# A convolution, attention and FFN block: a new order of the first slots and of the tail, and the way between two convolutions through DRAM

**Profile.** How to read it: one execution, slowest core, us unless ns; L and a number is a source line. 1 busy time by engine, 2 the same in 40 slices (tenths; PEclk the granted TensorE clock), 3 DMA queues, 4 the chain that set the end, 5 groups by cost and what they waited for, 6 DMA issues and landing times.

```text
span 188.5 us, 6709 instructions
## 1 busy us (share of the span) xinstructions
PE 163.7 (87%) x2840; PEld 79.9 (42%) x2840; DVE 102.0 (54%) x237; ACT 88.3 (47%) x183; POOL 63.9 (34%) x91
## 2 busy tenths in 40 slices
PE   6967959999999999999968899997939998799294
PEld 3311415454548465653737537644306441112141
DVE  1186323576766797987997988629151510013113
ACT  2055852868583846658553366252241354112112
POOL 3000205234463323629449268033073370300000
PEclk9999996999999999999996999999996999669969
DMA  5999998250000000000431412312334414433533
GB/s 149 291 301 233 214 220 165 69 96 2 3 3 3 3 3 3 3 3 3 98 69 32 97 39 62 79 30 72 70 97 96 111 42 98 102 93 82 161 129 111
DMA packets 17005, 16.68 MB, mean 89 GB/s; under 512 B 2128, under 2 KB 16720, under 8 KB 16848
## 3 DMA queue, kind: packets, MB, share of 16 engines
q1 hardware_dynamic: 16544, 15.74, 35.2%
q10 hardware_dynamic: 432, 0.52, 1.1%
HBM read 8.13 MB, written 2.10 MB: 54 GB/s over the span
## 4 chain that ended last, share of the span: by engine, by line
PE 34%; issue 18%; SPq 12%; POOL 11%; DVE 10%; ACT 6%; DMA 5%; POOLq 0%; DVEq 0%; ACTq 0%
SPq L307 12%; PE ps L648 9%; PE ps L674 4%; DMA wts<-in_weights 4%; PE ps L668 3%; POOL k L355 3%; DVE k L1025 3%; POOL y L374 3%; PE ps L755 3%; PE ps L717 2%; PE ps L732 2%; POOL qt L368 2%; PE ps L841 2%; DVE q L1032 1%; PE ps L797 1%
## 5 line engine op out<-in xcount | busy, mean ns | idle before, releaser
L648 PE MATMUL ps<-xc,dwf 96*32 96x480 f32 (+3 forms) x408 | 47.0, 601 | 5.8 <-DMA xc<-x 5.8
L648 PEld LDWEIGHTS ps<-xc,dwf 96*32 96x32 f32 x408 | 12.7, 118 | 33.0 <-issue 22.9
L368 POOL TENSOR_TENSOR qt<-q 128x512 f32<-128x512 f32 x8 | 10.3, 1286 | 36.2 <-ACT q L465 36.2
L431 ACT ACTIVATE hid<-ps,wts 128x512 f32<-128x512 f32 x28 | 17.7, 681 | 6.2 <-PE ps L668 6.2
L424 ACT ACTIVATE x<-ps,wts 128x512 f32<-128x512 f32 x15 | 10.2, 682 | 22.1 <-PE ps L648 22.1
L1095 DVE TENSOR_SCALAR x<-ps,bsum 128x512 f32<-128x512 f32 x7 | 5.2, 749 | 27.7 <-PE ps L674 27.7
L668 PE MATMUL ps<-x,w1s 64*128 64x512 f32 x60 | 16.9, 640 | 2.5 <-ACT x L424 2.2
L674 PE MATMUL ps<-hid,w2s 128*64 128x512 f32 x60 | 18.6, 667 | 0.1
L355 POOL TENSOR_TENSOR k<-k 128x640 f32<-128x640 f32 x8 | 12.3, 1539 | 13.8 <-ACT k L453 13.8
L717 PE MATMUL ps<-x,wts 64*64 64x512 f32 x32 | 10.0, 700 | 6.0 <-issue 2.3
L384 POOL TENSOR_TENSOR x<-xw,x 128x196 f32<-128x196 f32 x16 | 9.3, 601 | 17.3 <-ACT xw L525 10.9
(11 more groups left out here) (133 smaller groups left out, 278.3 us busy)
## 6 DMA issues: line engine op xcount, KB each, us to landing
xc<-in_x SPq DMA_DIRECT2D x16, 240.0 KB, 10.0
xc<-x SPq DMA_DIRECT2D x64, 60.0 KB, 2.0
xc<-in_x SPq DMA_DIRECT2D x8, 256.0 KB, 9.6
xc<-x SPq DMA_DIRECT2D x32, 64.0 KB, 2.0
out<-x SPq DMA_DIRECT2D x7, 256.0 KB, 2.5
tab<-in_tables SPq DMA_DIRECT2D x1, 1024.0 KB, 11.4
wts<-in_weights SPq DMA_DIRECT2D x1, 644.0 KB, 7.4
tap<-in_taps ACTq DMA_DIRECT2D x1, 210.0 KB, 4.0
```

The lines of the kernel that those rows point to most:

```text
L368: eng.tensor_tensor(qt[:, g % QB, 0:GC], q2[:, g % 2, 0:GC], q1[:, :], ALU.mult).then_inc(qt_ready, 1)
L431: eng.activation(hid[:, m % 2, a, :], bank(P_H + a), ACT.Relu, bias=ww(f"fb1_{m // NG}")).then_inc(h_ready[a], 1)
L648: last = eng.matmul(out_ps[32 * q:32 * q + 32, :, :, to], dwf[:, s, q % 2, i, :], src[:, :, :, of], start=(i == 0), stop=False, skip_group ...
```

**Timings so far.**

| what | before |
|---|---|
| time, median of three runs | 189.38 us |
| the profiled execution's own time | 190.28 us |
| its span, first to last instruction | 188.5 us |
| TensorE busy | 163.7 us (87%) |
| VectorE, ScalarE, GpSimd busy | 102.0, 88.3, 63.9 us |
| mean granted TensorE clock | 0.946 |
| TensorE busy from 20 to 30 us, and from 130 to 140 us | 7.67 and 6.91 of 10 us |
| TensorE begins the last projection and the last convolution at | 157.39 and 178.04 us |
| mean rate of the DMA over the span | 89 GB/s |

**Task.**

```python
def _attn(xw, wq, wkv, pos, scale_p, dwc_w, dwc_b, proj_w, proj_b):
    ...
    q = xw @ wq.T
    kv = xw @ wkv.T
    k, v = (kv[..., :C], kv[..., C:])
    k = k + pos
    sc = jax.nn.softplus(scale_p)
    q = (jax.nn.relu(q) + 1e-06) / sc
    k = (jax.nn.relu(k) + 1e-06) / sc
    q, k = (_focus(q), _focus(k))
    ...
    z = 1.0 / (jnp.einsum('bic,bc->bi', q, k.sum(axis=1)) + 1e-06)
    ...
    kv2 = jnp.einsum('bjc,bjd->bcd', k, v)
    y = jnp.einsum('bic,bcd,bi->bid', q, kv2, z)
    ...
    fm = lax.conv_general_dilated(fm, dwc_w, (1, 1), 'SAME', ..., feature_group_count=hd)   # 5x5 on v
    ...
    y = y + fm.transpose(0, 2, 3, 1).reshape(-1, N, hd)
    ...
    return y @ proj_w.T + proj_b

def _forward(x, ...):
    C = x.shape[1]
    x = x + _conv_bn(x, dw0_w, dw0_s, dw0_b, groups=C)          # 3x3, one channel each
    x = x + _ffn(x, f0_w1, f0_s1, f0_b1, f0_w2, f0_s2, f0_b2)
    x = x + _windowed_attn(x, wq, wkv, pos, scale_p, dwc_w, dwc_b, proj_w, proj_b)   # 7x7 windows
    x = x + _conv_bn(x, dw1_w, dw1_s, dw1_b, groups=C)
    x = x + _ffn(x, f1_w1, f1_s1, f1_b1, f1_w2, f1_s2, f1_b2)
    return x
```

**Change tried.** In slots 1 to 4 TensorE begins with the FFN's first product and the next convolution, and then takes query, keys, values and norms; the lists of the other engines follow that order. From chunk 3 on the reciprocals of the norms are written to PSUM, and the sum of an image's remaining tokens too. The last chunk of the 5x5 convolution moves from slot 10 to slot 9. Between attention and the second convolution a chunk is written to a DRAM tensor `mid` with one transfer and read from there with three; `third` waits for that write alone, and `xw` has two buffers. In the tail convolutions and FFN products come in pairs, and the two halves of the last convolution are placed apart; there ScalarE and VectorE share the hidden rows from convolution 12 on, before from 13 on (those of 13 lie in other PSUM banks now). Waits that follow from the new order alone are left out below.

```diff
+    mid = nc.dram_tensor("mid", [B, C, HW, HW], F32).ap()
...
-        xw = sb("xw", 128, GP, PX)
+        xw = sb("xw", 128, 2, GP, PX)
...
-        FM_SLOT = {5: 1, 6: 2, 9: 3, 10: 5}
+        FM_SLOT = {5: 1, 6: 2, 9: 3}
+        FM_LAST = 5
...
-                b, g = m % NB, m
+                b, g = m % NB, m % NG
                 dst = xc[:, b].rearrange("p k n -> p k n")
                 for dy in (1, 0, 2):
                     to = slice(max(0, 1 - dy) * HW, PX - max(0, dy - 1) * HW)
                     of = slice(max(0, dy - 1) * HW, PX - max(0, 1 - dy) * HW)
                     eng.dma_start(dst[32 * dy:32 * dy + 32, :, to], by_row(src)[:, 8 * g:8 * g + 8, of]).then_inc(xc_in[b], 16)
-
-            def rows_on_chip(c):
-
-                b = c % NB
-                for dy in (1, 0, 2):
-                    to = slice(max(0, 1 - dy) * HW, PX - max(0, dy - 1) * HW)
-                    of = slice(max(0, dy - 1) * HW, PX - max(0, 1 - dy) * HW)
-                    for k in range(4):
-                        src = x3[32 * k:32 * k + 32, c % 2, :].rearrange("p (j n) -> p j n", j=GP)
-                        eng.dma_start(xc[32 * dy:32 * dy + 32, b, k:8:4, to], src[:, :, of]).then_inc(xc_in[b], 16)
 
             rows(x, 0)
             eng.dma_start(wts[:, :], weights).then_inc(w_in, 16)
...
             for m in range(NB, NG):
                 eng.wait_ge(conv_ps, m - NB + 1)
                 rows(x, m)
+            def store(c, js):
+                eng.dma_start(by_channel(out)[c][:, js], flat(x2[:, c]).rearrange("p (j n) -> p j n", j=GP)[:, js]).then_inc(stored, 16)
+
             for c in range(NG):
-                if 4 <= c < 6:
-                    eng.wait_ge(x2_ready, NG + c - 3)
-                    eng.dma_start(by_channel(out)[c - 4], flat(x2[:, c - 4]).rearrange("p (j n) -> p j n", j=GP)).then_inc(stored, 16)
+                if c >= 5:
+                    eng.wait_ge(x2_ready, NG + c - 4)
+                    store(c - 5, slice(0, GP))
                 eng.wait_ge(x3_ready, c + 1)
+                eng.dma_start(by_channel(mid)[c], x3[:, c % 2, :].rearrange("p (j n) -> p j n", j=GP)).then_inc(mid_out, 16)
+                eng.wait_ge(mid_out, 16 * (c + 1))
                 eng.wait_ge(conv_ps, NG + c - NB + 1)
-                rows_on_chip(c)
-            for c in range(2, NG):
-                js = slice(0, GP if c < NG - 1 else 1)
+                rows(mid, NG + c)
+            for c in range(3, NG):
                 eng.wait_ge(x2_ready, NG + c + 1)
-                eng.dma_start(by_channel(out)[c][:, js], flat(x2[:, c]).rearrange("p (j n) -> p j n", j=GP)[:, js]).then_inc(stored, 16)
+                store(c, slice(0, GP if c < NG - 1 else 1))
...
-                    eng.wait_ge(xc_in[(c - 2) % NB], 96 + 192 * ((c - 2) // NB + 1))
-                dst = x3[:, c % 2, :]
+                    eng.wait_ge(mid_out, 16 * (c - 1))
...
-                if 1 <= n < 5:
-                    cube_q(n - 1)
+                if n == 11:
+                    y_sum(5)
                 if 0 <= n - 7 < NG:
                     third(n - 7)
-                if n >= 6:
+                if 6 <= n < 11:
                     y_sum(n - 6)
                 if 0 <= n - 2 < NG:
                     v_masks(n - 2)
-                if 5 <= n <= NG:
+                if 1 <= n <= NG:
...
+                if n == 9:
+                    take_yt(n - 6)
+                    take_fm(FM_LAST)
+                if n >= 6 and n != 9:
                     take_yt(n - 6)
                 if n - 1 < NG:
+                    take_v_full(n - 1)
                     q_square(n - 1)
-                    take_v_full(n - 1)
...
             ffn2(0)
             for n in range(1, 5):
+                ffn1(n, n)
+                conv(n + 1, n + 1)
                 query(n - 1, n)
                 kv_full(n - 1, n)
-                ffn1(n, n)
-                if n >= 3:
-                    key_value_full(n - 3, n)
-                conv(n + 1, n + 1)
-                ffn2(n)
-                kv_rest(n - 1)
+                kv_rest(n - 1, n)
                 if n >= 3:
                     key_value_rest(n - 3)
                 if n >= 2:
                     q_norms(n - 2)
+                ffn2(n)
                 if n == 1:
                     setup_pads()
+                if n >= 3:
+                    key_value_full(n - 3, n)
             for n in range(5, 11):
                 m = conv_of(n)
-                if m is not None and n > 5:
-                    conv(m, n)
-                if n - 3 < NG:
+                if n == 5:
+                    ffn1(m, n)
+                    attend(n - 5, n)
                     key_value_full(n - 3, n)
-                if n >= 7:
-                    project(n - 7, n)
-                if n == 5:
-                    attend(n - 5, n)
                     window_conv(FM_REST_SLOT[n], n)
-                if m is not None:
-                    ffn1(m, n)
-                if n > 5:
+                else:
+                    if m is not None:
+                        conv(m, n)
+                    if n - 3 < NG:
+                        key_value_full(n - 3, n)
+                    if n >= 7:
+                        project(n - 7, n)
+                    if m is not None:
+                        ffn1(m, n)
                     attend(n - 5, n)
                 if n in FM_SLOT:
                     window_conv(FM_SLOT[n], n)
...
                         ffn2(m)
                 if n == 9:
                     window_conv(FM_REST_SLOT[n], n)
+                    turn_y(n - 6, n)
                 if n - 1 < NG:
-                    kv_rest(n - 1)
+                    kv_rest(n - 1, n)
                 if n - 3 < NG:
                     key_value_rest(n - 3)
                 if n - 2 < NG:
                     q_norms(n - 2)
-                if n >= 6:
+                if n == 9:
+                    window_conv(FM_LAST, n)
+                elif n >= 6:
                     turn_y(n - 6, n)
                 if n - 1 < NG:
                     kv_full(n - 1, n)
...
             turn_y(6, 12)
             ffn1(11, 12)
             project(6, 13)
+            turn_y(7, 13)
             ffn2(11)
-            turn_y(7, 13)
+            project(7, 13)
             conv(12, 13)
-            project(7, 13)
+            conv(13, 14)
             ffn1(12, 13)
-            conv(13, 14)
+            ffn1(13, 14)
             ffn2(12)
-            ffn1(13, 14)
+            ffn2(13)
             conv(14, 15)
-            ffn2(13)
+            conv(15, 16, slice(0, 1))
             ffn1(14, 15)
-            conv(15, 16)
+            conv(15, 16, slice(1, 2))
+            ffn1_half(0)
             ffn2(14)
-            ffn1_half(0)
             ffn1_half(1)
             ffn2_half(0)
             ffn2_half(1)
...
+                part = rat[:, 0, :]
+                if f >= 3:
+                    eng.wait_ge(z_ps, f - 2)
+                    part = bank(P_A)[:, 7 * VC:7 * VC + 20]
+                link(eng.reciprocal(part.rearrange("p (k s) -> p k s", k=2), nrm[:, 1:3, :]))
                 if f >= 1:
                     eng.wait_ge(foc_ready, f)
                 if f >= 2:
                     eng.wait_ge(geps_ready, f - 1)
                 eng.tensor_tensor(rat[:, 1, :].rearrange("p (k s) -> p k s", k=2), nrm[:, 0:4:3, :],
-                                  rat[:, 0, :].rearrange("p (k s) -> p k s", k=2), ALU.mult).then_inc(ratio_ready, 1)
...
-                    pads_focus()
-                if n >= 3:
-                    take_kv_full(n - 3)
+                if n >= 4:
+                    take_kv_full(n - 4)
                 if n >= 2:
                     norm2(n - 2)
                     norm6(n - 2)
                     ratios(n - 2)
                     k_focus(n - 2)
+                if n == 1:
+                    pads_focus()
+                q_first(n - 1)
+                k_full(n - 1)
                 k_rest(n - 1)
                 if n >= 3:
                     take_kv_rest(n - 3)
...
                     take_pads()
                 if n == 2:
                     scale_taps(1)
+            take_kv_full(1)
...
-                for w in range(1, 3):
-                    link(eng.scalar_tensor_tensor(yr[:, :, :], zr[:, :, w, :], cc("mask3")[:, w:w + 1], yr[:, :, :], ALU.mult, ALU.add))
+                link(eng.scalar_tensor_tensor(yr[:, :, :], zr[:, :, 1, :], cc("mask3")[:, 1:2], yr[:, :, :], ALU.mult, ALU.add))
+                rest = zr[:, :, 0, :]
+                link(eng.scalar_tensor_tensor(rest, zr[:, :, 2, :], cc("mask3")[:, 2:3], yr[:, :, :], ALU.mult, ALU.add))
                 full = z[:, :, 0:4 * VC].rearrange("p a (s c) -> p a s c", c=VC)
                 eng.tensor_tensor(den[:, 0, :, 0:4, :], full[:, :, :, C:VC], e[:, :, 0:4, :], ALU.add)
-                link(eng.tensor_tensor(den[:, 0, :, 4, :], yr[:, :, C:VC], e[:, :, 4, :], ALU.add))
```

(125 more changed lines are left out.)

4 lines of the change are left out of this document (1 added, 3 removed).

**Predicted.** The tail was taken as the bound: SyncE's copy issues before, TensorE after. 154 + 21 + 2 us made 177 us of span, 11 us saved; the first slots perhaps 1 to 2 us more. Predicted 176 us, range 169 to 183 us.

**After the run.** New time over old: 0.955, so faster.

The changed kernel takes 181.75 us, median of four runs, against 189.85 us for the kernel before beside it: a ratio of 0.955, 95% interval 0.949 to 0.961, so 8.6 us saved (0.0452 x 189.85). The profile that came with the timing, and those of two experiments (the copies put back, GpSimd's order undone), are of slower executions, of 189.4 to 190.8 us, which the ratios leave out.

What follows compares the result with a forecast made beforehand.

Steps and rivals of the forecast that it cites:

- 177 us of span: Whole kernel: end at 154 + 21 + 2 us of last addition and store, 11 us saved.
- The tail is bound by SyncE's issues, twelve of 0.64 us a chunk: Tail from 152.40 us: SyncE issues on-chip copies one after another, 7.7 us a chunk, three chunks queued, until 175.98 us.
- A chunk takes SyncE 5 us by the new way, and the last data is there 8 us behind the last addition; then TensorE is the limit: Tail: 0.6 + 2.5 + 3 x 0.6 us a chunk, data near 160 us at the latest, then TensorE 21 us.
- The forecast's own other way: Second convolutions from slot 8: store, wait, loads in series, 720 KB in 8 us; 193 us, slower by over 1%: 0.03.
- The last projection comes 3 us earlier, without GpSimd's wait for copies: Attention's end: its last projection, at 157 us before, should come 3 us earlier without GpSimd's wait for copies.
- The first slots bring 1 to 2 us: First slots: the new order fills some of TensorE's 2.3 us idle from 20 to 30 us, perhaps 1 to 2 us.
- The PSUM rewrites count as nothing; the 5x5 chunk only moves: Ratios and sums in PSUM count as nothing; the last 5x5 chunk only moves work from slot 10 to 9.
- A convolution and two products, 5.2 us, and 2 us for the last addition and store: Tail on TensorE: 2.9 + 1.1 + 1.2 = 5.2 us for each of four chunks, 21 us, then 2 us.

**Why the prediction was right in direction and its sum was not.**

The kernel became 8.6 us faster, where 13 were forecast; the time of 181.75 us lies in the range, near its upper end. The forecast was 177 us of span, less 1 to 2 us for the first slots, given as a time of 176 us; but a time is longer than its span (190.28 us against 188.5 us before the change), so the sum itself came to about 177 to 178 us of time.

The main cause of the measured outcome is two things, and their prices add up to it. The way of the chunks through DRAM, put alone into the kernel before, saves 5.1 us (ratio 0.973), and taken out of the changed kernel it costs 4.9 us. GpSimd's new order, the sixth of its eight attention sums (one a chunk) ahead of the addition of chunk 4, is worth 3.4 us (1.7 to 5.2): with that order alone undone the kernel takes 0.973 of the time before instead of 0.955. That the two make up the whole of the 8.6 us holds only as a balance: the profiles also show up to 3.5 us gained ahead of the fifth attention sum, which no run isolates, and 2.6 us lost behind the start of the last convolution.

Step by step:

- *The tail is bound by SyncE's issues, twelve of 0.64 us a chunk.* Right. With the copies put back into the changed kernel, SyncE issues from 141.7 us on almost without a pause, and 3.7 us of the 8.6 us remain.
- *A chunk takes SyncE 5 us by the new way, and the last data is there 8 us behind the last addition; then TensorE is the limit.* This is the step that failed. It left out that three chunks queue up: their additions end within 6 us (144.6 to 150.2 us), so at 5 us a chunk and 3 us for the last load the data comes at 144.65 + 15 + 3 = 162.7 us, some 12 us behind the last addition and not 8. And it had the store too short: it was taken at 2.5 us, the median landing of the output's stores before the change. The first of the three lands in 2.15 us; the next two are issued behind the 736 KB that the chunk before is still loading, and land in 4.63 and 4.04 us. SyncE took 4.0 us for the first chunk, 7.1 us for the second, and the loads of the last landed 4.6 us after their issue, not 3. So 15.1 us lie between the last addition (150.2 us) and the last convolution (165.3 us), and TensorE, which was to be the limit, waits 5.7 us for loads. With the output's stores moved out of the way the landings stayed at 4.58 and 4.25 us, so it is the loads ahead of a store that make it late. The forecast's own other way, the store, its wait and the loads in series, had this form right, but priced the loads at the 89 GB/s that the DMA moved on average over the span, 8 us; behind the last issue they took 4.6 us, at 207 GB/s. The Trainium skill, "DMA: Bandwidth & Descriptors", section "Two DMAs through the same engine are not ordered", says that within one queue of a DMA engine descriptors start in order; the trace agrees, as a store behind loads of 4.5 us lands in 4.6 us, though that could also come of sharing the engines with them.
- *The last projection comes 3 us earlier, without GpSimd's wait for copies.* Far too little: it begins at 146.6 us instead of 157.4. The last attention sum is 7.75 us earlier, but not because the wait for copies is gone: with the DRAM way alone it began at 149.3 us, as before. Before the change only the very last addition, behind all the sums, waited for copies in the tail, 6.4 us. The wait that counted was GpSimd's for ScalarE, 5.3 us in the addition of chunk 4, ahead of a sum that TensorE needed: from the fifth sum to the last 19.6 us passed before, 15.4 after, and 19.7 with that order undone. That line of the diff was not weighed at all.
- *The first slots bring 1 to 2 us.* They brought nothing that lasts to the fifth chunk: TensorE is busy for 9.75 us from 20 to 30 us, 7.67 before, but the fifth chunk's cube of the queries begins on GpSimd at 68.92 us, before the change at 68.91.
- *The PSUM rewrites count as nothing; the 5x5 chunk only moves.* Not isolated. From the fifth to the eighth cube of the queries 37.3 us pass instead of 39.1, and the fifth attention sum begins 3.5 us earlier; VectorE is busy for 97.1 us instead of 102.0, and the small product of the norm ratios takes 0.17 us in place of 0.46 us on average. But an execution of the changed kernel with only a product of the tail moved, 180.59 us long, has its fifth sum at 130.4 us, later than the 129.4 us of before, so the 3.5 us are not in every execution.
- *A convolution and two products, 5.2 us, and 2 us for the last addition and store are what the sum has behind the start of the last convolution.* That was too little for the kernel before as well, where 10.5 us pass; they became 13.1 us: the paired order puts a product behind the last load, and it and the convolution ran at the lower clock (0.50 granted, 1.2 GHz, from 165 to 170 us). With the product ahead of the load again 8.9 us pass there in the trace, and 8.7 us with the DRAM way alone in the old order; in time that move showed no gain (181.38 us), and why its profiled execution was 4.5 us later by the fifth attention sum stays open.

The sum: 7.75 us from the earlier sum and 5.0 us from the shorter way, less 2.6 us at the end, are the 10.1 us between the two profiled spans, of which the executions of the timing show 8.6. That 177 us of span was forecast and 178.4 us profiled is luck: the last projection began 7.4 us earlier than the sum had it (146.6 us, not 154), and from there to the end 31.8 us passed, not 23.

**What to carry to other kernels.**

A transfer's landing time by itself is not its price in a chain: where a store follows the loads of the chunk before on one queue, take the loads' time for it, and where several chunks queue up, count each of them. When a chain is shortened, ask what delivers its first link: a good third of this gain came from one engine's list, in which an operation that waited for another engine stood ahead of one that was ready and needed elsewhere. And in the order of a tail, try what needs no load ahead of the wait for it: in the trace the end behind the wait was 8.9 us so, not 13.1, at a clock of 1.00 and not 0.50, though the measured time showed no gain.

**What the runs showed of the hardware.**

A tiny VectorE operation was held until its neighbour on GpSimd was done. Before the change the product of the norm ratios (20 elements, both inputs in SBUF) in slot 7:

```profile
88.52 1.29 POOL L374 TENSOR_TENSOR y<-y,fm 128x512 f32<-128x512 f32 x1
...
88.73 1.12 DVE L1056 TENSOR_TENSOR rat<-nrm,rat 128x20 f32<-128x20 f32 x1
```

After it, one input in PSUM:

```profile
86.78 1.28 POOL L374 TENSOR_TENSOR y<-y,fm 128x512 f32<-128x512 f32 x1
...
87.14 0.17 DVE L1079 TENSOR_TENSOR rat<-nrm,ps 128x20 f32<-128x20 f32 x1
```

Before, VectorE's operation ends at 89.85 us, GpSimd's at 89.81 us. Of the nine such products of before, the three that began during this GpSimd operation took 1.12, 0.94 and 0.97 us, and the six that met an idle GpSimd 0.18 us each. After, the three that fall into the same GpSimd operation take 0.17 us each. The Trainium skill, "SBUF — State Buffer", section "Who interferes with whom", says that a VectorE instruction with two SBUF inputs contends with a GpSimd instruction that reads SBUF, and that this contention is an exclusive lock; the trace agrees, 1.12 us against 0.17 us.
